# First expert stage: another order for its first group, and the second group's rows begun one block earlier

### Which function is being tuned?

```python
# first stage, its end: values = (segment_sum(att * v[destination], origin) @ W1 + b1) @ W2 + b2
x = x + (layernorm(x) + values)                    # _L0_gnn_ref returns x_norm_in + values
xf = layernorm(x)
# second stage
gp = softmax(xf @ Wr + br)                         # 4 groups, the best 2 kept
ep = softmax(einsum('nd,gde->nge', xf, Wgate) + bgate)   # 4 experts in each, the best 2 kept
tw = (w_group[:, :, None] * w_exp * 0.5).reshape(N, 16)
for e in range(16):
    h = silu(xf @ W1[e]) * (xf @ W3[e])
    out = out + tw[:, e:e + 1] * (h @ W2[e])
x = x + out
```

### What was edited?

In `aggregate_values`, GpSimd also gathers the second group's sums (after each tile of the first group's values has been added), and the second group's rows are scaled and normalised there. In `dense0_phase`, body 0 has an order of its own on VectorE and ScalarE; the second group's sums are added and its statistics taken ahead of the first routing; its four turns stand between the first group's products and go to the banks `pt`, `po[0]`, `po[1]` and `ptr`; the low part of W2 is made by GpSimd in four parts, not by VectorE in one; and the rows of group 2 are loaded ahead of W2.

```diff
         statistics(1, 2)
+        scales(1)
...
         statistic(v.tensor_scalar(early.ve1[:], early.mv1[:, :, 1], 1e-5, None, ALU.add))
-        scales(1)
...
-        early.norm(act_, 0)
+        for n in range(2):
+            early.norm(act_, n)
...
         for n, _, _, _, _ in coming:
             pool.wait_ge(early.weight_low[n], KC)
+        power(1, early.rs[1], early.ve[1])
...
         for t in range(T):
             gather_values(pool, k, early, 0, t)
-        power(1, early.rs[1], early.ve[1])
+        for t in range(T):
+            pool.wait_ge(early.added, t + 1)
+            gather_values(pool, k, early, 1, t)
         power(2, early.rs1, early.ve1)
...
-        turn_bank = [ptr, pa[0], pa[1], pc[0]]
+        pt = c.ps("pt")
+        turn_banks = [[ptr, pa[0], pa[1], pc[0]], [pt, po[0], po[1], ptr]]
...
+            load(2, 2)
             sp.dma_start(w2_stage, chunks(a["e_w2"])).then_inc(w2_in, 16)
-            load(2, 2)
             widen_mix(0)
-            sp.wait_ge(w2_low, 1)
+            sp.wait_ge(w2_low, KC)
             load(3, 3)
...
-                if in_range(i, c_, 2):
+                if in_range(i, c_, 2) and g:
                     power(g + 2, 0)
...
             for t in range(T):
-                gather(1, t)
+                gather(2, t)
             power(1, 1)
-            for t in range(T):
-                gather(2, t)
+            pool.wait_ge(w2_high, 1)
+            for cc in range(KC):
+                pool.tensor_tensor(w["w2"][1][:, cc, :], w2_stage[:, cc, :], w["w2"][0][:, cc, :].bitcast(F32), ALU.subtract)\
+                    .then_inc(w2_low, 1)
+            power(2, 0)
...
             pool.wait_ge(place_made, 1)
+            body(0, 0)
             bodies(pool, body)
...
-                bank = turn_bank[t] if g == 0 else ptr
+                bank = turn_bank(g, t)
...
-                if g == 0:
-                    v.wait_ge(w2_high, 1)
-                    v.tensor_tensor(w["w2"][1][:], w2_stage, w["w2"][0][:].bitcast(F32), ALU.subtract).then_inc(w2_low, 1)
...
+            def first_body():
+                chunk(0, 0)
+                for t in range(3):
+                    low(1, 1, t)
+                scale_up(0, 1)
+                front0(0, 2, False)
+                scale_gate(0, 1)
+                low(1, 1, 3)
+                scale_mix(0, 0)
+                scale_mix(0, 1)
+                low_hidden(0, 0)
+                front0_end(2)
+                low_hidden(0, 1)
+                scale_up(0, 2)
+                add(2, 2, 0)
+                add(2, 2, 1)
+                scale_gate(0, 2)
+                scale_mix(0, 2)
+                add(2, 2, 2)
+                low_hidden(0, 2)
+                scale_up(0, 3)
+                add(2, 2, 3)
+                front1_begin(0, 2, 0)
+                front1_begin(0, 2, 1)
+                scale_gate(0, 3)
+                scale_mix(0, 3)
+                front1_begin(0, 2, 2)
+                low_hidden(0, 3)
+                routing(1, {7: lambda: front1(0, 2), 15: lambda: front1_end(2)})
+                for t in range(T):
+                    back(0, 0, t)
...
-            for t in range(T):
-                low(0, 0, t)
-            for t in range(T):
+            for t in range(3):
                 add(1, 1, t)
-            v.wait_ge(consts, 2)
+            low(0, 0, 0)
+            low(0, 0, 1)
+            add(1, 1, 3)
+            low(0, 0, 2)
+            low(0, 0, 3)
             for t in range(T - 1):
                 front1_begin(0, 1, t)
+            front1(0, 1)
+            front0_begin(0, 2)
+            front1_end(1)
+            v.wait_ge(consts, 2)
             v.wait_ge(routed_in, 16)
             routing(0, {})
-            front1(0, 1)
-            front1_end(1)
+            first_body()
             bodies(v, body)
...
-            def norm1(g, u):
+            def norm1(g, u, ts=range(T)):
                 act_.wait_ge(shift_made[1], g + 1)
-                for t in range(tiles(g)):
+                for t in ts[:tiles(g)]:
...
+            def first_body():
+                tanh(0, 0)
+                high(1, 1, 0)
+                high(1, 1, 1)
+                act_.wait_ge(w2_in, 16)
+                act_.activation(w["w2"][0][:], w2_stage, ACT.Copy).then_inc(w2_high, 1)
+                high(1, 1, 2)
+                mix_copy(0)
+                tanh(0, 1)
+                high(1, 1, 3)
+                split(0, 0)
+                split(0, 1)
+                norm0(2, 2, 0)
+                norm0(2, 2, 1)
+                tanh(0, 2)
+                norm0(2, 2, 2)
+                norm0(2, 2, 3)
+                split(0, 2)
+                tanh(0, 3)
+                logits_copy(1)
+                split(0, 3)
+                softmax_exp(1)
...
             norm1(0, 0)
             high(0, 0, T - 1)
-            early.norm(act_, 1)
             logits_copy(0)
+            norm1(1, 1, range(2))
             softmax_exp(0)
-            act_.wait_ge(w2_in, 16)
-            act_.activation(w["w2"][0][:], w2_stage, ACT.Copy).then_inc(w2_high, 1)
+            norm1(1, 1, range(2, T))
+            first_body()
             bodies(act_, body)
...
-            def turn(g, t, first=False):
+            def turn(g, t):
                 pe.wait_ge(x1_normed, 4 * g + t + 1)
-                bank = turn_bank[t] if first else ptr
-                if t and not first:
+                bank = turn_bank(g, t)
+                if g > 1 and t:
                     pe.wait_ge(xl_made, 4 * g + t)
-                elif not first:
+                if g > 1 and t == 0 or g == 1 and t == 3:
                     pe.wait_ge(mix_out, T * g)
...
-                    pe.wait_ge(w2_low, 1)
+                    pe.wait_ge(w2_low, KC)
...
                 if g == 0:
-                    for cc in range(2):
-                        up(0, 0, cc, "w1", pa, up_done)
-                        up(0, 0, cc, "w3", pc, gate_done)
-                    turn_mix(0)
+                    up(0, 0, 0, "w1", pa, up_done)
                     turn(1, 0)
                     turn(1, 1)
+                    up(0, 0, 0, "w3", pc, gate_done)
+                    turn(1, 2)
+                    up(0, 0, 1, "w1", pa, up_done, lambda: turn_mix(0))
+                    up(0, 0, 1, "w3", pc, gate_done)
+                    turn(1, 3)
...
-                if mid:
-                    turn(g + 1, 2)
+                    if mid:
+                        turn(g + 1, 2)
                 up(g, n, 2, "w1", pa, up_done)
-                if mid and tiles(g + 1) == T:
+                if g and mid and tiles(g + 1) == T:
                     turn(g + 1, 3)
...
             for t in range(T):
-                turn(0, t, True)
+                turn(0, t)
             logits(0, 0)
             turn_logits(0)
+            body(0, 0)
             bodies(pe, body)
```

More of the change, by code:

```diff
@@ L1298, in bodies @@
         def bodies(eng, body):
-            for c_ in range(NG):
+            for c_ in range(1, NG):
                 body(0, c_)
@@ L1309, in tile_pairs, with turn_bank @@
             return rows[:].rearrange("p (a b n) -> p a b n", a=2, b=2)[:, :, b, :]
+        def turn_bank(g, t):
+            return turn_banks[g][t] if g < 2 else ptr
         def y_place(g, t):
```

### Where does the old version spend its time?

One profiled execution on the slowest core, in us unless ns is written; L12 is line 12 of the kernel. 1 busy time (PEld: TensorE's weight loads), 2 busy tenths in 40 slices (PEclk: granted clock), 3 DMA queues, 4 the chain that ended last, 5 costly groups with the idle time before them and its releaser, 6 DMA issues. The chain is left out here.

```text
span 2413.5 us, 32951 instructions
## 1 busy us (share of the span) xinstructions
PE 2253.6 (93%) x10507; PEld 1811.3 (75%) x10510; DVE 1780.6 (74%) x4214; ACT 1156.4 (48%) x2176; POOL 678.3 (28%) x618
## 2 busy tenths in 40 slices
PE   6799976899999999999789999999997899999998
PEld 4577755688888888888568888888876677777776
DVE  8578796788888888886556755555566688888886
ACT  7564322355555555564532222222235766667652
POOL 6455112232222221210222222222233333333320
PEclk9899987899999999999899999999998899999999
DMA  5211133232432333321543344334356566666631
GB/s 167 60 52 52 22 118 114 62 109 66 109 95 77 110 85 91 110 62 56 168 152 131 128 138 138 128 126 137 127 165 202 116 174 154 153 174 157 150 109 48
DMA packets 158752, 277.00 MB, mean 115 GB/s; under 512 B 35858, under 2 KB 36626, under 8 KB 158358
## 3 DMA queue, kind: packets, MB, share of 16 engines
q1 hardware_dynamic: 125894, 208.13, 26.7%
q0 software_dynamic: 32720, 67.19, 12.6%
HBM read 185.82 MB, written 100.41 MB: 119 GB/s over the span
## 5 line engine op out<-in xcount | busy, mean ns | idle before, releaser
L2398 ACT ACTIVATE conv_h<-conv_h 128x512 f32<-128x512 f32 x79 | 49.9, 632 | 304.1 <-DVE conv_h L2327 252.3
L2875 POOL DMA_INDIRECT next_own<-message,net_slot_d x75 | 126.4, 1685 | 148.6 <-DMA next_own<-own 131.0
L2296 DVE TENSOR_TENSOR conv_yl<-conv_pty,conv_yh 128x512 fp32r<-128x512 f32 x79 | 54.6, 691 | 151.5 <-ACT conv_yh L2388 142.0
L1372 POOL TENSOR_TENSOR d_rs<-d_ve,net_half_neg 128x4 f32<-128x4 f32 x37 | 37.3, 1008 | 345.1 <-DVE d_ve L1429 292.9
L68 PE MATMUL conv_p<-conv_w_hi,conv_yh 128*128 128x512 f32 x316 | 132.2, 418 | 1.2 <-DVE conv_yl L2296 1.2
L68 PE MATMUL d_pa<-d_xh,xp_w_hi 128*128 128x512 f32 (+1 forms) x320 | 130.0, 406 | 0.5 <-DVE d_act_out L1498 0.5
L68 PE MATMUL d_pc<-d_xh,shared_wv_hi 128*128 128x512 f32 (+1 forms) x320 | 126.6, 396 | 0.0
L70 PE MATMUL conv_p<-conv_w_hi,conv_yl 128*128 128x512 f32 x316 | 126.2, 399 | 0.0
L69 PE MATMUL conv_p<-conv_w_lo,conv_yh 128*128 128x512 f32 x316 | 126.1, 399 | 0.0
L70 PE MATMUL conv_p<-conv_w_hi,conv_hl 128*128 128x512 f32 x316 | 125.5, 397 | 0.0
L70 PE MATMUL d_pa<-d_xh,xp_w_lo 128*128 128x512 f32 (+1 forms) x320 | 124.7, 390 | 0.0
(11 more groups left out here) (634 smaller groups left out, 7337.3 us busy)
## 6 DMA issues: line engine op xcount, KB each, us to landing
conv_yin<-y SPq DMA_DIRECT2D x79, 256.0 KB, 2.7
h<-conv_h SPq DMA_DIRECT2D x79, 256.0 KB, 2.0
own<-xp_own_buf SPq DMA_DIRECT2D x79, 256.0 KB, 2.0
next_own<-own SPq DMA_DIRECT2D x79, 256.0 KB, 4.3
next_x<-y SPq DMA_DIRECT2D x79, 256.0 KB, 3.7
out<-d_res SPq DMA_DIRECT2D x79, 256.0 KB, 2.7
y<-d_y SPq DMA_DIRECT2D x78, 256.0 KB
d_x<-in_x SPq DMA_DIRECT2D x10, 1024.0 KB, 7.6
```

Of the source, the lines that this page charges most:

```text
L1372: pool.tensor_tensor(rs[n][:], ve[n][:], k.half_neg[:, 0:T], ALU.pow).then_inc(pow_done[n], 1)
L2296: v.tensor_tensor(lo[:, t % 2, :], bank[t % 2][:], hi[:, t % 2, :].bitcast(F32), ALU.subtract)\
L2398: act_.activation(h[:, t, :], h[:, t, :], ACT.Relu).then_inc(h_made, 1)
L2875: pool.indirect_dma_start(own[n][:, t, :], None, k.message2[:, :], bass.IndirectOffsetOnAxis(ap=k.slot["d"][:, T * g + t:T * g + t + 1], a ...
```

### How fast was the old version?

| | before |
|---|---|
| time, median of 3 (us) | 2407.37 (2407.31 to 2407.48) |
| profiled execution: its own time, its span (us) | 2415.4, 2413.5 |
| mean granted TensorE clock | 0.969 |
| TensorE busy (us, share of the span) | 2253.6, 93% |
| VectorE | 1780.6, 74% |
| ScalarE | 1156.4, 48% |
| GpSimd | 678.3, 28% |

### What did the forecast say?

TensorE's work was taken to bound the expert stage, with other time only in its first body. 13.3 less 0.4 less 0.5 gave 12.4 us off 2407.4, hence 2395.0 us, range 2391.0 to 2401.0.

### What happened to the run time?

Change in run time: -0.47%.

The changed kernel took 2396.25 us (median of 4 runs, 2394.80 to 2396.75) against 2407.34 us before (4 runs): 11.1 us less, a ratio of 0.9953 with a 95% interval of 0.9941 to 0.9965.

The account below looks back on a forecast made before the run.

Parts of the forecast that it names:

- The place and the mechanism: Expert stage's first body, alone holding TensorE idle time: turns wait for one shared bank, second group's rows follow routing.
- The ceiling: First body: of 19.0 us with TensorE busy 7.50, 26 instructions at 0.22 us need 5.7, so at most 13.3 can go.
- GpSimd takes the W2 subtraction: First body: the 2.28 us subtraction for the third weight moves from VectorE to GpSimd, with no cost entered for it.
- VectorE as the next limit: First body: VectorE's 31.0 us from 429.6 end at 460.6, against TensorE's 460.2; nearly meeting, so 0.4 us is taken off.
- The aggregation block: Aggregation block: four added gathers, 1.3 us each, fit GpSimd's 4.19 us wait but about 0.5 us, lengthening the first turn's way.
- The other outcome: Aggregation block: added gathers delay first group's gathers and last power by 5.2 us, gap returns elsewhere; 2412.6 us; slower chance 0.03.

### Why was the prediction right?

The forecast was 2395.0 us with a range of 2391.0 to 2401.0; the kernel took 2396.25 us. The place and the mechanism were right, one step was not, and two sizes were off against each other.

**The cause of the gain.** The gain is idle time and half-clock time of TensorE in the first body of the expert stage. From the stage's first normalised row to the transpose of the second group's mixing weights it took 66.54 us before and 55.67 us after: 10.87 of the 11.1 us measured. TensorE has the same 204 instructions there; it was idle for 8.1 us less, and the other 2.8 us are the same work at a higher mean clock (0.87 against 0.78). The idle time before was three waits of the second group's turns, 4.73, 1.58 and 5.19 us, for the one PSUM bank to be emptied.

Two parts of the change were taken back, one at a time. With the second group's gathers and normalisation put back into the stage, the stretch was 5.2 us longer (the kernel 4.4 us), since the routing started 4.9 us later. With one bank shared by the second group's turns, on a kernel that had its turns behind the first mix transpose, the stretch was 5.9 us longer (the kernel 6.2 us, 2403.41 against 2397.18), since each turn waited for the one ahead to be split. So the full gain needs both. That 5.2 and 5.9 make 11.1 doesn't show that nothing else has a part: the two weren't taken away in one kernel, and the new order of VectorE and ScalarE and the earlier load of the third group's rows were not taken back alone. With the turns put behind the mix transpose, in banks of their own, the stretch was 0.8 us longer than in the changed kernel, but 4.2 us longer than in the changed kernel without the collision told below, so what their place between the products is worth stays open.

**The ceiling, predicted as 13.3 us.** This was what could go at most of the 19.0 us in which TensorE had been busy for 7.50. It priced the 26 instructions there at 0.22 us each, 5.7 us, but twelve of them are the turns' transposes, and at the full clock a turn of four takes 0.43 us (two turns of the changed kernel start at 413.08 and 413.51). By that, 12 at 0.11 and 14 at 0.22 us make 4.4 us, not 5.7, and the ceiling is 14.6 us. With GpSimd's subtractions held until the routing was over, the stretch was 52.26 us, 14.3 less than before, which is close to it. So this term was 1.3 us too small.

**GpSimd takes the W2 subtraction, counted as free.** This is the step that failed. The prediction only moved VectorE's 2.28 us for the low part of W2 to GpSimd and gave it no cost there. GpSimd's four subtractions, 5.05 us in all, fell on the end of the first routing, and VectorE's small operations under them grew: the four multiplications for the mixing weights from 0.43 to 2.44 us, one multiplication of 128x80 from 0.24 to 0.95. TensorE stood idle for 3.39 us, then ran for some 4 us with a clock down to 0.50. Holding the subtractions back until the routing had ended removed all of it and shortened the stretch by 3.4 us: 1.84 us by the first mix transpose's earlier place, the rest by the clock, which no longer fell. The kernel's time fell by 1.75 us to 2394.50, which is inside the intervals. With the subtraction on VectorE, in one operation early in the body, the stretch was 1.75 us shorter than in the changed kernel (2394.36 us). By the traces the move, where it was put, was a loss and not a gain; the timed runs point the same way without settling it.

The pattern of the rows fits the Trainium skill, "SBUF — State Buffer", section "Who interferes with whom": a VectorE instruction with two SBUF inputs contends with a GpSimd instruction that reads SBUF, one with a single SBUF input outside the 2-port modes does not, and `tensor_scalar` can enter such a mode. The trace agrees. The stretched operations are multiplications of two SBUF tiles and a `tensor_scalar` (0.87 us for 0.18); the reduction (0.24), the reciprocal (0.28) and, with the subtractions held back, the operations with one input in PSUM (0.68) kept their times. The `tensor_scalar` began at 417.38 and ended at 418.25, just behind GpSimd's first subtraction, which ran from 416.87 to 418.23: it waited until the other instruction was over, as that section has it. So did the long multiplications, which ended at 419.55, 420.71 and 421.94, and GpSimd's next three subtractions at 419.45, 420.67 and 421.91.

**VectorE as the next limit, -0.4 us.** The prediction added 31.0 us of VectorE's work to the end of the first routing and got a stretch of at least 53.6 us. VectorE didn't bind by its amount of work: with the subtractions held back the stretch was 52.26 us. Of the 31.0 us, 2.28 had gone to GpSimd, and the first routing ended 20.6 us behind the stage's first row, not 22.6 as before. From there to the stretch's end VectorE was busy for 27.3 of 31.6 us. In the last 19.9 us of the stretch of the changed kernel TensorE was busy throughout.

**The aggregation block, -0.5 us.** The way from the last bias addition to the stage's first row was 17.06 us before and 17.07 after. The four gathers overfilled GpSimd's wait by a little: the last of them ended at 395.77 and the last power began at 395.80, 0.48 us behind the start of the operation that makes its input, where it was 0.24 us before. These 0.24 us were made up ahead of it, as that operation came 14.16 us behind the last bias addition and not 14.42.

The sum by measurement: 14.3 us from the body without the collision, less 3.4 for the collision, is 10.9 us, against 12.4 predicted (13.3 less 0.4 less 0.5). The 3.4 us left out were offset by a ceiling 1.0 us below what went and by 0.9 us taken off for costs that did not show; that these errors nearly met is luck. The other outcome that it named, 2412.6 us by added gathers that delay the first group's by 5.2 us, did not come about: the first group's four gathers went first, 1.3 to 1.4 us apart as before, and the last power was held up by 0.24 us.

### What carries over to other kernels?

Work handed to GpSimd is not free because GpSimd is idle: look at what VectorE does in the same microseconds, and put it beside operations that read from PSUM, not beside a chain of small operations on SBUF tiles that somebody waits for. Where a turn through PSUM waits for the one before to be emptied by two other engines, give each a bank of its own: that was worth 5.9 us here for four turns. Compare two orders only when nothing else stretches one of them, as GpSimd did here. And price transposes and products apart when a gap's work is summed.

### What did the runs show of the hardware?

- A VectorE operation of 0.17 us lasted up to 1.23 us while GpSimd subtracted 128x512 tiles, so that 0.43 us of work became 2.44. GpSimd's own four took 5.05 us in the collision and 5.05 us out of it: VectorE paid.
- After 3.39 us without work the clock was still at 1.00 when TensorE resumed at 422.1; it read 0.86, 0.50 and 0.78 in the next three windows of about 2 us and was back at 1.00 by 428. The loss came after the gap, under full work.
- In the changed kernel's profile the clock was at 1.00 (2.4 GHz) from 410 us, 11.8 us behind the stage's first row. With the subtractions held back, in an otherwise equal start, it was still at 0.50 (1.2 GHz) until about 15 us behind it, as in the kernel before. What set this off wasn't tried. Here it bought nothing, since TensorE then stood before a wait whose end VectorE set; it made the wait longer. It is a reason to read differences of a microsecond from durations and waits, not from lengths alone.
